# Two transformer layers on one core: an opening loaded and ordered otherwise, and one DVE copy moved in the second attention

## The chip, the core and the metric

The kernel runs on one core of a Trainium2 chip. The metric is the device time of one execution in microseconds (us). An execution is profiled by the hardware, which gives the start and length of each instruction on the engines PE (TensorE), DVE (VectorE), ACT (ScalarE), POOL (GpSimd) and SP (SyncE, which only issues transfers here).

## The reference

Eight sequences of 256 rows and width 256 pass through two layers. All four blocks normalise their input first (layer norm without weights) and add their output to it:

```python
x = x + L0_xattn(layernorm(x), ctx)   # 16 heads of 16, softmax, clip at 1e-12, divided by the sum again, biases
x = x + L0_ffn(layernorm(x))          # silu(gate) * up, then down; inputs AND weights quantized to FP4 in blocks of 16
x = x + L1_xattn(layernorm(x), ctx)   # 16 heads of 64, masked
x = x + L1_ffn(layernorm(x))          # 256 -> 1024 -> 256, piecewise linear GELU, values rounded to 1/256
```

The FP4 step takes the largest absolute value of each block of 16, divides by a sixth of it, rounds to the grid 0, 0.5, 1, 1.5, 2, 3, 4, 6 and multiplies back. It is done on the three weights of L0_ffn (gate and up 704x256, down 256x704) once, and on activations in each group.

## The kernel before

The 2048 rows are worked in four groups of 512 (`GROUPS`, four tiles of 128). All is written out by hand: each engine has its own list of instructions (`@block.sync`, `gpsimd`, `scalar`, `vector`, `tensor`), and semaphores join them. There is no planner. The PSUM has eight banks; the class `Jobs` says which bank each product goes to and how many uses of that bank came before, and from it come the values on which engines wait (`filled` by PE, `drained` by ACT or DVE).

**The passes.** The opening computes layer 0's attention of the first group. The middle of a group is the FP4 FFN of layer 0 and the attention of layer 1 (`fp4_and_layer1`). A crossing is the last FFN of one group, with the attention of layer 0 of the next group. So the order is opening, middle 0, crossing 0, middle 1, ... , middle 3, closing.

**The loads.** SP issues ctx, x, gate, up, down, mask, `wo0`, then the six weights of layer 1 (1 MB each). ACT issues `wk0`, `wv0`, ident, `wq0`, then the small biases `bk0` and `bq0` (L482, four transfers of single floats), `bv0` and others. Before the first heads PE waits for all of it (L1341, L1342).

**The first heads** (`layer0_heads`, on DVE L859, on ACT L573, on PE L1195). 32 units of one head and one sequence go in eight rounds of four. In round r DVE takes the row maxima of four score tiles (L865), then the inverse sums and the normalisation (L870, L873); ACT does the exponentials (L578) and moves transposed probabilities out of PSUM (L511); PE makes scores (L1152), transposes (L1078), the weighted sums (L1175) and a key product of layer 1 (L1063). In this opening alone, DVE also quantizes the FFN weights in six pieces. A piece has a scale half (`scale_piece`, four operations from L731) and, after ACT's `piece_steps` (L571), a round half (`round_piece`, three operations from L747). Pieces 0 and 1 (768 columns) come before the heads, and one half piece of pieces 2 to 5 (768, 768, 704, 704 columns) at the end of each of the eight rounds. From round 3 on PE transposes quantized weights, four blocks a job (`transpose_weights`, L1088), in bank 7, which the key products use as well, and ACT moves each block out by itself (`evacuate_weights`, L499).

**From the heads to the FFN.** DVE adds the first half of the attention's output to x (`sum_half(0)`, L907), normalises, quantizes it, in between does the last `over_sums` (L857), for which PE's second `layer0_out` (L1191) waits, then does the same with the second half. In the opening PE then transposes the three jobs of the down weights and only then makes the first three products for layer 1's values (`VALUES_FIRST`), since the down weights lie where these values go (`big_q`). ACT moves out the down weights and the first values before it makes the steps of the first half (L632), for which DVE waits. In the other groups PE makes two of these products among the last heads, and ACT moves the first of them out there.

**Attention of layer 1** (`fp4_and_layer1`, second part). Eight pairs of heads, four units each. PE's order for a pair p is: transposes of p (L1078), scores of p+2 (L1236, into four banks that the row maxima of the pair before them must have left), weighted sum of p (L1256). DVE's order from pair 2 on is: masked maxima of four units (L951, one unit after the other), inverse sums, copy of the first transposed unit of the pair before (`evacuate_probsT`, L963), copy of a weighted sum (L968). The fourth transpose of a pair goes to the bank that the first one's copy leaves. POOL multiplies the probabilities (L436).

## Time and profile before

| | us |
|---|---|
| runs of the kernel | 982.34, 985.46, 987.91 (median 985.46) |
| the profiled execution | 986.99 |
| its span, first to last instruction | 985.0 |

| engine | busy us | share |
|---|---|---|
| PE | 908.4 | 92% |
| PE weight load | 589.3 | 60% |
| DVE | 697.3 | 71% |
| ACT | 600.6 | 61% |
| POOL | 194.3 | 20% |

The page cuts the span in 40 slices of 24.6 us. The DMA engines are at nine tenths in the first slice and four tenths in the second, and nearly idle afterwards; PE is at three tenths in the first slice, eight in the next three and eight or nine in nearly all others. The device time of an execution is about 2 us more than its span. "Idle before" an instruction is time in which its engine did nothing, and the releaser is what ended it.

### The profile page before, as it was taken

Reading aid. Unit: us, or ns where it says so; the run is one execution under the profiler, and the core shown is the slowest. Engines: PE = TensorE matmul, PEld = TensorE weight load, DVE = VectorE, ACT = ScalarE, POOL = GpSimd, SP = SyncE. Lnnn points to the kernel's source line nnn. Section 1 sums busy time; section 2 is a strip of 40 time slices with the busy share of each in tenths; the row PEclk is TensorE's granted clock in tenths of the full one; section 3 lists DMA queues with packets and bytes.
Section 4 is the critical chain, followed back from the end, with each engine's and each line's share of the span. In section 5 each row is a group of like instructions: output and inputs, shape, how many; then the busy total and the mean of one; then the engine's idle time right before and its main releaser. Section 6 shows DMA issues by size and latency. Waiting matters only on the chain.

```text
span 985.0 us, 16026 instructions
## 1 busy us (share of the span) xinstructions
PE 908.4 (92%) x5508; PEld 589.3 (60%) x5508; DVE 697.3 (71%) x2188; ACT 600.6 (61%) x1675; POOL 194.3 (20%) x307
## 2 busy tenths in 40 slices
PE   3888899999999999999998999999998999999985
PEld 1445565577565556476665656566755556557743
DVE  5799584574798887375498878366488988547358
ACT  2588443793479842696268953398267964379442
POOL 2000000574000000287000000077300000048200
PEclk8899999999999999999999999999999999999989
DMA  9400000000000010000000000000000000000000
GB/s 299 176 1 1 2 26 22 1 1 2 0 1 13 12 27 1 21 2 1 0 1 7 17 28 1 21 2 1 1 1 1 18 7 1 0 1 2 1 1 22
DMA packets 14943, 18.33 MB, mean 19 GB/s; under 512 B 3472, under 2 KB 12048, under 8 KB 14864
## 3 DMA queue, kind: packets, MB, share of 16 engines
q1 hardware_dynamic: 12800, 15.53, 4.8%
q10 hardware_dynamic: 2064, 1.78, 0.6%
q8 instruction: 45, 0.74, 0.3%
q14 instruction: 34, 0.28, 0.1%
HBM read 15.21 MB, written 2.10 MB: 18 GB/s over the span
## 4 chain that ended last, share of the span: by engine, by line
PE 62%; DVE 17%; ACT 12%; issue 4%; SPq 2%; DMA 1%; POOL 0%; POOLq 0%; DVEq 0%; ACTq 0%
PE bank L1063 26%; PE bank L1078 8%; PE bank L1256 5%; PE bank L1325 5%; PE bank L1118 4%; PE bank L1236 4%; ACT ring L578 4%; PE bank L1175 3%; DVE row_max L865 3%; PE bank L1152 3%; ACT ring L511 2%; ACT ring L620 2%; SPq L398 1%; DMA w_s<-w 1%; DVE ring L951 1%
## 5 line engine op out<-in xcount | busy, mean ns | idle before, releaser
L425 POOL TENSOR_TENSOR rstd<-var_eps,minus_half 128x2 f32<-128x2 f32 x32 | 22.7, 714 | 633.6 <-DVE var_eps L780 633.6
L511 ACT ACTIVATE ring<-bank 128x512 f32<-128x512 f32 x224 | 123.2, 609 | 25.7 <-PE bank L1078 24.8
L436 POOL TENSOR_TENSOR ring<-ring,row_inv 128x256 f32<-128x256 f32 x192 | 111.8, 615 | 93.3 <-DVE row_inv L958 93.3
L1078 PE MATMUL bank<-ident_s,ring 128*128 128x128 f32 x768 | 107.4, 281 | 4.8 <-POOL ring L436 2.3
L1078 PEld LDWEIGHTS bank<-ident_s,ring 128*128 128x128 f32 x768 | 83.1, 142 | 42.5 <-issue 20.0
L620 ACT ACTIVATE ring<-ring,row_max 128x256 f32<-128x256 f32 x192 | 95.1, 497 | 15.8 <-DVE row_max L951 15.5
L951 DVE CUSTOM_DVE_ANT_0 ring<-bank,maskbias 128x256 f32<-128x256 f32 x192 | 69.9, 420 | 36.5 <-issue 36.5
L578 ACT ACTIVATE ring<-bank,row_max 128x256 f32<-128x256 f32 x192 | 88.4, 493 | 10.5 <-DVE row_max L865 10.4
L1063 PE MATMUL bank<-ctxT_s,wk_s 128*128 128x512 f32 x160 | 79.1, 620 | 13.9 <-DVE wk_s L1025 7.1
L865 DVE TENSOR_REDUCE row_max<-bank 128x2 f32<-128x512 f32 x128 | 79.3, 681 | 10.0 <-PE bank L1152 9.7
L1063 PE MATMUL bank<-wgu_s,act_s 128*128 128x352 f32 x256 | 78.4, 459 | 0.0
L1063 PE MATMUL bank<-wv_s,ctxT_s 128*128 128x512 f32 (+1 forms) x192 | 74.7, 523 | 0.0
L1118 PE MATMUL bank<-w_s,big_q 128*128 128x256 f32 x256 | 59.3, 383 | 6.2 <-DVE big_q L830 6.2
L1236 PE MATMUL bank<-big_v,big_k 64*128 64x256 f32 x512 | 63.9, 389 | 0.6 <-DVE row_max L951 0.6
L1256 PE MATMUL bank<-ring,big_q 128*64 128x256 f32 x512 | 62.3, 385 | 1.6 <-ACT ring L511 1.6
L1063 PEld LDWEIGHTS bank<-wgu_s,act_s 128*128 128x128 f32 x256 | 47.7, 190 | 25.6 <-issue 1.9
L873 DVE TENSOR_SCALAR ring<-ring,row_inv 128x256 f32<-128x256 f32 x192 | 59.1, 350 | 3.4
L1063 PE MATMUL bank<-act_s,w_s 128*128 128x512 f32 x128 | 58.9, 620 | 2.1 <-ACT ring L505 1.3
L1118 PEld LDWEIGHTS bank<-w_s,big_q 128*128 128x128 f32 x256 | 47.9, 190 | 20.0 <-DVE big_q L830 8.6
L1063 PE MATMUL bank<-act_s,wq_s 128*128 128x512 f32 x128 | 57.0, 598 | 3.1 <-issue 3.1
L1325 PE MATMUL bank<-wo_s,big_c 128*128 128x256 f32 x256 | 56.3, 381 | 0.0
L1236 PEld LDWEIGHTS bank<-big_v,big_k 64*128 64x128 f32 x512 | 47.5, 186 | 14.6 <-issue 10.2
(159 smaller groups left out, 1663.4 us busy)
## 6 DMA issues: line engine op xcount, KB each, us to landing
ctxT_s<-ctxT SPq DMA_DIRECT2D x4, 512.0 KB, 3.6
x_s<-x SPq DMA_DIRECT2D x4, 512.0 KB, 3.9
w_s<-w SPq DMA_DIRECT2D x2, 1024.0 KB, 15.6
out<-act_s SPq DMA_DIRECT2D x16, 128.0 KB, 1.7
wk_s<-wk SPq DMA_DIRECT2D x1, 1024.0 KB, 12.7
wv_s<-wv SPq DMA_DIRECT2D x1, 1024.0 KB, 13.8
wq_s<-wq SPq DMA_DIRECT2D x1, 1024.0 KB, 16.0
wo_s<-wo SPq DMA_DIRECT2D x1, 1024.0 KB, 17.8
```

The lines of the kernel that those rows point to most:

```text
L436: ins = pool.tensor_tensor(probs1[i % PRING1][:, a, :], probs1[i % PRING1][:, a, :], row_inv[:, i, a:a + 1].to_broadcast([P, SEQ]), ALU.mult)
L511: act.activation(probsT[u % TRING][:, :, :].rearrange("p a q -> p (a q)"), psum(at, key)[:], ACT.Copy).then_inc(drain(at, key), 1)
L578: ins = act.activation(probs0[i % PRING0][:, a, :], psum(at, ("s0", i))[:, a * SEQ:(a + 1) * SEQ], ACT.Exp, bias=row_max[:, i, a:a + 1], a ...
L620: ins = act.activation(probs1[i % PRING1][:, a, :], probs1[i % PRING1][:, a, :], ACT.Exp, scale=-1.0, bias=row_max[:, i, a:a + 1], accum_o ...
L865: dve.tensor_reduce(row_max[:, i, :], psum(at, ("s0", i))[:].rearrange("p (a k) -> p a k", a=2), AX_X, ALU.max, negate=True).then_inc(max0, 1)
L951: ins = dve.tensor_tensor_reduce(probs1[i % PRING1][:, a, :], psum(at, ("s1", i))[:, a * SEQ:(a + 1) * SEQ], maskbias[:, 2 * b + a, :], -1 ...
L1063: ins = pe.matmul(dst, lhsT, rhs, start=(n == 0), stop=(n == len(pairs) - 1))
L1078: ins = pe.transpose(psum(at, key)[:, c * SEQ + a * P:c * SEQ + (a + 1) * P], tile[:, a, c * P:(c + 1) * P], ident_s[:])
L1118: ins = pe.matmul(psum(at, key)[:, n * DM:(n + 1) * DM], yT[:, m, t * P:(t + 1) * P], w2_s[:, m, :], start=(m == 0 and n == 0), stop=(m == ...
L1236: ins = pe.matmul(psum(at, key)[:, a * SEQ:(a + 1) * SEQ], q1[rows, p, b * SEQ + a * P:b * SEQ + (a + 1) * P], k1[rows, p, b * SEQ:(b + 1) ...
L1256: ins = pe.matmul(psum(at, key)[DK1 * j:DK1 * (j + 1), b * SEQ:(b + 1) * SEQ], v1[:, 2 * b + c, DK1 * head:DK1 * (head + 1)], probsT[u % T ...
L1325: ins = pe.matmul(psum(at, key)[:, 0:DM], c1[:, p, t * P:(t + 1) * P], wo1_s[:, p, :], start=(p == 0), stop=(p == PAIRS - 1))
```

## The change

1. **Loads.** SP issues x first, then ctx, the four small biases `bk0` and `bq0` (formerly on ACT), then the FFN weights. The mask goes first on ACT's list instead of on SP's. `wv0` comes after `wq0`.
2. **Gate and up as one matrix** of 1408 rows, 11 rows of 128, without padding. Pieces are 768, 768, 768, 512 columns of it, then two of down (704). ACT packs `wk0` (formerly DVE), DVE clears less, and POOL turns the mask into a bias before its first power and adds the output bias to x only when the first row maximum is done.
3. **Order of pieces.** Before the heads: piece 0 and the scale half of piece 1. At the ends of the eight rounds: round 1, scale 2, round 2, scale 3, round 3, scale 4, round 4, scale 5. The last round half follows `sum_half(0)`. ACT's steps come in even rounds, not in odd ones.
4. **One move a job.** A transposed job leaves PSUM in one ACT instruction instead of four, and earlier in the round, on PE as on ACT.
5. **From the heads to the FFN.** The down weights lie in `big_c`. The first group takes the order of the other groups; the three jobs of down are transposed behind the first and the second gate and up products (two and one).
6. **Warm-up.** Four matmuls of zeros at the very start of PE. The opening's transposes of x take banks 2 and 3.
7. **Attention of layer 1, all groups.** From pair 2 on DVE does the first inverse sum and the copy of the transposed unit ahead of the fourth masked maximum.

```diff
-WEIGHTS_AMONG_HEADS = 6
+UP_ROWS = 2 * FF0 // P
+ROWS_A_PIECE = 3
+WEIGHTS_AMONG_HEADS = -(-UP_ROWS // 2)
-PIECE = FC0 * DM // 2
-PIECES_FIRST = 2
+PIECE = ROWS_A_PIECE * DM
...
+            load_group(0)
             load_ctx(0)
-            load_group(0)
+            for src, dst in ((bk0, bk0_s), (bq0, bq0_s)):
+                for half in range(2):
+                    sp.dma_start(dst[64 * half:64 * (half + 1), :], without_padding(src, half), allow_slow_non_contiguous=True).then_inc(keys_loaded, 16)
...
 def evacuate_weights(at, n):
-                for j, (w, r, c) in enumerate(weight_jobs[n]):
-                    src = psum(at, key)[:, j * P:(j + 1) * P]
...
-                    ins = act.activation(dst, src, ACT.Copy)
-                ins.then_inc(drain(at, key), 1)
+                src = psum(at, key)[:, 0:len(job) * P].rearrange("p (c q) -> p c q", c=columns)
...
+                act.activation(dst, src, ACT.Copy).then_inc(drain(at, key), 1)
...
                         for i in (first, first + 1):
                             evacuate_probsT(at, 0, i)
+                        if with_weights and r >= WEIGHTS_FROM:
+                            evacuate_weights(at, r - WEIGHTS_FROM)
...
-                        if with_weights and r >= WEIGHTS_FROM:
-                            evacuate_weights(at, r - WEIGHTS_FROM)
-                        if with_weights and r < ROUNDS0 and r % 2 == 1:
-                            piece_steps(PIECES_FIRST + r // 2)
+                        if with_weights and r >= 2 and r % 2 == 0:
+                            piece_steps(r // 2 + 1)
...
-                        half_piece = scale_piece if r % 2 == 0 else round_piece
-                        half_piece(PIECES_FIRST + r // 2)
+                        half_piece = round_piece if r % 2 == 0 else scale_piece
+                        half_piece(1 + (r + 1) // 2)
...
                 sum_half(0)
+                if g == 0:
+                    round_piece(len(weight_pieces) - 1)
                 ln_normalize(n, 0, res_a, xn)
...
                     masked_maxima(now[2])
+                    if p >= 2:
+                        inverse_sums(now[0])
+                        evacuate_probsT(now[0] - 4)
                     masked_maxima(now[3])
-                    inverse_sums(now[0])
+                    if p < 2:
+                        inverse_sums(now[0])
                     inverse_sums(now[1])
                     if p >= 2:
-                        evacuate_probsT(now[0] - 4)
                         weighted(p - 2)
...
-                    if r > ROUNDS0 and not with_weights:
-                        values(middle_pass(group), *VALUES_FIRST[0])
+                    if r > ROUNDS0:
+                        values(middles[group], *VALUES_FIRST[0])
...
                     if t == 0:
+                        if g == 0:
+                            transpose_weights(at, WEIGHTS_AMONG_HEADS)
+                            transpose_weights(at, WEIGHTS_AMONG_HEADS + 1)
                         pe.wait_ge(rounded, ROUND_OPS * (g * QUANTS + 2))
                         transpose_xn(at, 1, 1, xn)
...
+            pe.wait_ge(consts_set, 4)
+            zeros = v0[:].rearrange("p t i n d -> p (t i n d)")
+            for n in range(WARM_UP):
+                pe.matmul(bank[7][:], zeros[:, 0:P], zeros[:, 0:512], start=True, stop=True)
```

Three places where rows move. The rows are the program's instructions in the order of one engine, equal neighbours counted; line numbers of the change are its own.

PE from the last round of the first heads to the first gate and up products, before (`L1088` are weight transposes, `wv_s` products are layer 1's values):

```order
L1191 MATMUL bank<-wo_s,big_c 128x256 x4
L1078 MATMUL bank<-ident_s,big_k 128x128 x8
L1088 MATMUL bank<-ident_s,act_s 128x128 x4
L1175 MATMUL bank<-ring,v 32x256 x8
L1175 MATMUL bank<-ring,ones_by_head 32x256 x8
L1191 MATMUL bank<-wo_s,big_c 128x256 x4
L1088 MATMUL bank<-ident_s,big_q 128x128 x12
L1063 MATMUL bank<-wv_s,ctxT_s 128x512 x6
L1071 MATMUL bank<-ident_s,act_s 128x128 x4
L1063 MATMUL bank<-wv_s,ctxT_s 128x512 x2
L1063 MATMUL bank<-wgu_s,act_s 128x352 x8
L1071 MATMUL bank<-ident_s,act_s 128x128 x4
```

and now:

```order
L1195 MATMUL bank<-wo_s,big_c 128x256 x4
L1092 MATMUL bank<-ident_s,act_s 128x128 x2
L1082 MATMUL bank<-ident_s,big_k 128x128 x8
L1067 MATMUL bank<-wv_s,ctxT_s 128x512 x2
L1179 MATMUL bank<-ring,v 32x256 x8
L1179 MATMUL bank<-ring,ones_by_head 32x256 x8
L1067 MATMUL bank<-wv_s,ctxT_s 128x512 x2
L1195 MATMUL bank<-wo_s,big_c 128x256 x4
L1067 MATMUL bank<-wv_s,ctxT_s 128x512 x2
L1075 MATMUL bank<-ident_s,act_s 128x128 x4
L1067 MATMUL bank<-wv_s,ctxT_s 128x512 x2
L1067 MATMUL bank<-wgu_s,act_s 128x352 x8
```

Three products for the values stand around the second `layer0_out` now, and the twelve transposes of down no longer lie between it and the FFN.

ACT in a round of the first heads (round 7), before (`L578` exponentials, `L571` steps of a piece, `L585` the inverse of a sum):

```order
L537 ACTIVATE big_v<-bank 128x512
L511 ACTIVATE ring<-bank 128x512 x2
L585 ACTIVATE big_c<-bank,two 128x256
L511 ACTIVATE ring<-bank 128x512 x2
L499 ACTIVATE wgu_s<-bank 128x128 x4
L571 ACTIVATE big_q<-big_q 128x704
L578 ACTIVATE ring,row_sum<-bank,row_max 128x256 x4
L578 ACTIVATE big_k,row_sum<-bank,row_max 128x256 x4
```

and now:

```order
L538 ACTIVATE big_v<-bank 128x512
L512 ACTIVATE ring<-bank 128x512 x2
L501 ACTIVATE wgu_s<-bank 128x2x256
L586 ACTIVATE big_c<-bank,two 128x256
L512 ACTIVATE ring<-bank 128x512 x2
L579 ACTIVATE ring,row_sum<-bank,row_max 128x256 x4
L579 ACTIVATE big_k,row_sum<-bank,row_max 128x256 x4
```

The job leaves in one instruction and ahead of the last two probabilities, and no steps stand ahead of the exponentials in this round.

DVE in the attention of layer 1, pair 3 of any group, from the fourth masked maximum's neighbourhood on, before:

```order
L951 ISA row_max 128x1
L948 MEMSET holder 128x1
L951 ISA act_s,row_max<-bank,maskbias 128x256
L951 ISA row_max 128x1
L951 ISA act_s,row_max<-bank,maskbias 128x256
L951 ISA row_max 128x1
L958 RECIPROCAL row_inv<-row_sum 128x2 x2
L963 COPY ring<-bank 128x512
L968 COPY big_c<-bank 128x512
L958 RECIPROCAL row_inv<-row_sum 128x2
```

and now:

```order
L957 ISA act_s,row_max<-bank,maskbias 128x256
L957 ISA row_max 128x1
L964 RECIPROCAL row_inv<-row_sum 128x2
L969 COPY ring<-bank 128x512
L954 MEMSET holder 128x1
L957 ISA act_s,row_max<-bank,maskbias 128x256
L957 ISA row_max 128x1
L957 ISA act_s,row_max<-bank,maskbias 128x256
L957 ISA row_max 128x1
L964 RECIPROCAL row_inv<-row_sum 128x2
L974 COPY big_c<-bank 128x512
L964 RECIPROCAL row_inv<-row_sum 128x2
```

The copy of the transposed unit (`COPY ring`) now precedes the fourth unit's masked maximum (its two `ISA act_s` rows), the copy of the weighted sum still follows it.

## Rows read from the trace of the kernel before

**Rows 1.** The page of the profile, its head: span and instructions.

```profile
span 985.0 us, 16026 instructions
```

**Rows 2.** Windows: stretch, its us, busy (xcount) by engine, PEclk, DMA share, GB/s.

```profile
40.00:42.00 2.00, 2.00 (x7) 1.20 (x6) 1.90 (x4) 0.60 (x1) 0.00 (x0) 0.50 0.00 0
84.00:92.00 8.00, 7.02 (x71) 4.27 (x72) 7.79 (x20) 6.89 (x26) 0.00 (x0) 1.00 0.01 4
111.00:113.00 2.00, 2.00 (x9) 1.70 (x8) 0.00 (x0) 0.10 (x1) 0.00 (x0) 0.50 0.00 0
```

**Rows 3.** Timeline of the DMA queues: start us, us, engine line op out<-in xcount.

```profile
4.85 3.78 ACTq L482 DMA_DIRECT2D bq_s<-bq  x2
...
16.55 10.35 SPq L398 DMA_DIRECT2D w_s<-w  x2
```

**Rows 4.** Timeline of PE, after the last weights: idle before it <-releaser in brackets.

```profile
38.34 2.90 PE L1063 MATMUL bank<-ctxT_s,wk_s 128*128 128x512 f32 x4 [2.05 <-DMA w_s<-w]
...
44.79 1.88 PE L1063 MATMUL bank<-ctxT_s,wk_s 128*128 128x512 f32 x4
```

**Rows 5.** Timeline of DVE, rounds 1 to 7 of the first heads.

```profile
43.95 2.48 DVE L865 TENSOR_REDUCE row_max<-bank 128x2 f32<-128x512 f32 x4 [1.73 <-PE bank L1152]
...
58.93 0.95 DVE L731 TENSOR_REDUCE block_max<-act_s 128x48 f32<-128x768 f32 x1
...
61.49 2.48 DVE L865 TENSOR_REDUCE row_max<-bank 128x2 f32<-128x512 f32 x4
...
69.97 2.48 DVE L865 TENSOR_REDUCE row_max<-bank 128x2 f32<-128x512 f32 x4
...
77.66 2.48 DVE L865 TENSOR_REDUCE row_max<-bank 128x2 f32<-128x512 f32 x4
...
84.14 0.89 DVE L747 SCALAR_TENSOR_TENSOR big_q<-big_q 128x704 f32<-128x704 f32 x1
...
86.80 2.47 DVE L865 TENSOR_REDUCE row_max<-bank 128x2 f32<-128x512 f32 x4
...
94.49 2.47 DVE L865 TENSOR_REDUCE row_max<-bank 128x2 f32<-128x512 f32 x4
```

**Rows 6.** Timeline of DVE, first group, from the heads to the FFN.

```profile
103.56 0.68 DVE L907 TENSOR_TENSOR res_a<-bank,x_s 128x512 f32<-128x512 f32 x1
...
109.06 0.42 DVE L857 TENSOR_TENSOR big_c<-bank,big_c 128x256 f32<-128x256 f32 x1
...
117.47 0.69 DVE L747 SCALAR_TENSOR_TENSOR act_s<-ring,act_s 128x512 f32<-128x512 f32 x1 [7.99 <-ACT ring L632]
```

**Rows 7.** Timeline of PE, the same stretch.

```profile
109.53 2.48 PE L1191 MATMUL bank<-wo_s,big_c 128*128 128x256 f32 x8 [3.41 <-DVE big_c L857]
...
128.47 4.90 PE L1063 MATMUL bank<-wgu_s,act_s 128*128 128x352 f32 x16
```

**Rows 8.** Timeline of DVE, second group, the same place.

```profile
341.87 0.69 DVE L907 TENSOR_TENSOR res_a<-bank,x_s 128x512 f32<-128x512 f32 x1 [1.47 <-PE bank L1191]
...
344.64 0.73 DVE L785 TENSOR_SCALAR act_s<-res_a,moments,rstd 128x256 f32<-128x256 f32 x2 [0.81 <-POOL rstd L425]
```

**Rows 9.** Timeline of PE, second group, the same place.

```profile
359.12 4.90 PE L1063 MATMUL bank<-wgu_s,act_s 128*128 128x352 f32 x16
```

**Rows 10.** Timeline of DVE, attention of layer 1, first group.

```profile
187.24 0.08 DVE L951 DVE_READ_ACCUMULATOR2_ANT row_max<- 128x1 f32 x1
...
198.10 0.69 DVE L963 COPY ring<-bank 128x512 f32<-128x512 f32 x1 [0.24 <-PE bank L1078]
```

**Rows 11.** Timeline of PE, the same stretch.

```profile
187.47 2.00 PE L1236 MATMUL bank<-big_v,big_k 64*128 64x256 f32 x16 [0.16 <-DVE row_max L951]
...
193.04 0.63 PE L1078 MATMUL bank<-ident_s,act_s 128*128 128x128 f32 x4 [0.24 <-DVE ring L963]
...
197.40 2.16 PE L1078 MATMUL bank<-ident_s,ring 128*128 128x128 f32 x16
199.49 1.78 PE L1236 MATMUL bank<-big_v,big_k 64*128 64x256 f32 x14
```

More of the change, by code:

```diff
@@ L49 @@
 FIRST_SCORES_AFTER = 4
+WARM_UP = 4
 FINISH_AT = range(2, 2 + TILES)
@@ L75, with __init__ @@
 class Pass:
-    def __init__(self, jobs, ahead, again, turn):
-        self.jobs, self.ahead, self.again, self.turn = jobs, ahead, again, turn
+    def __init__(self, jobs, ahead):
+        self.jobs, self.ahead = jobs, ahead
     def count(self, key, done):
         bank, n = self.jobs.place[key]
-        return self.turn * self.again[bank] + (self.ahead[bank] + n + done)
+        return self.ahead[bank] + n + done
 def jobs_layer0(with_last_layer):
@@ L131, in jobs_last_out, with jobs_middle @@
         jobs.add(("o2", h), 6 + h)
[L134 to L142 removed]
+def jobs_middle(with_weights):
     jobs = Jobs()
@@ L1261, in fp4_and_layer1 @@
             def fp4_and_layer1(at, g, next_at):
-                for t, n in VALUES_FIRST[2 if g > 0 else 0:]:
+                for t, n in VALUES_FIRST[2:]:
                     values(at, t, n)
@@ L1370 @@
+            last_hidden(closing_pass, last * 4 + 3, False)
+            last_out(closing_pass, last, range(FC1))
 def kernel(**inputs):
```

253 lines of the change are left out of this document (122 added, 131 removed).

## The prediction

> **What bounds the kernel now.** I read the page first: the span is 985.0 us [rows 1], and PE is the engine with the most work in it. The profiled execution took 986.99 us, 1.53 above the median of 985.46; sums are made against 986.99 and then carried to the median. About 0.5% (4.9 us) is what a measurement of this kernel can tell from no change.
>
> PE has little idle time, so I looked for the stretches in which something else ends last. There are four, all touched by the change.
>
> First, the loads. PE begins the first heads at 38.34, after 2.05 us of idleness ended by the last weights, and then runs four key matmuls in 2.90 us where the next round takes 1.88 [rows 4]. The windows show why: the granted clock is 0.50 at 40 to 42 us [rows 2], the lower level, 1.2 GHz, though PE had been idle for 2 us only.
>
> Second, the first heads. From 43.95 to 103.56 DVE works almost without a pause [rows 5, 6]: the row maxima of round 1 start at 43.95, those of rounds 3 to 7 at 61.49, 69.97, 77.66, 86.80 and 94.49, so rounds 1 and 2 last 17.54 us together and rounds 3 to 7 last 8.48, 7.69, 9.14, 7.69 and 9.07. From 84 to 92 us DVE is busy for 7.79 of 8, PE for 7.02 [rows 2], so PE's work hides behind DVE's.
>
> Third, the way to the FFN. DVE starts the first sum at 103.56 and PE the second set of gate and up products at 128.47, 24.91 us later [rows 6, 7]. In the second group, with the order that the change brings to the first, it is 341.87 to 359.12, 17.25 us [rows 8, 9]. The difference is DVE's 7.99 us of waiting for ACT's steps [rows 6].
>
> Fourth, the attention of layer 1. PE is dense there: transposes at 197.40, scores at 199.49 [rows 11]. DVE's copy of the first transposed unit waits 0.24 us for PE [rows 10], so DVE is ahead of it.
>
> **Part by part.**
>
> *Loads, packing, warm-up, masks: 0.* They make the opening's queries and scores earlier, but the first heads still wait for the last weights at 38.34 [rows 4], and the bytes are the same. If that cover were gone, each us of this part would count. Between -1 and +1: the order of transfers may shift the last landing by some tenths.
>
> *PE's clock at the start of the heads: +0.75.* With the opening done earlier, PE stands idle for longer before 38.34, so I expect the low clock from the first matmul. Four key matmuls then cost twice 1.88 = 3.8 us instead of 2.90, and the scores behind them come some tenths later or earlier with the moment at which the clock rises. Bounds 0 (as now) and +2 (transposes and scores at the low clock too).
>
> *Rounds 1 to 7: -3.7.* Seven half pieces stand there before and after. A 768 column scale half is 61.49-58.93 = 2.56 [rows 5]; two of its four operations shrink from 0.95 by some 0.07 with 704 columns, so 2.40. A 704 round half is 86.80-84.14 = 2.66; the 768 one, three operations of 0.95 instead of 0.89, some 2.86. By these slopes (0.16 and 0.20 a 64 columns) halves of 512 columns are 1.92 and 2.06. Before: 2.86, 2.56, 2.86, 2.40, 2.66, 2.40, 2.66 = 18.40. Now scale 2, round 2, scale 3, round 3, scale 4, round 4, scale 5: 2.56, 2.86, 1.92, 2.06, 2.40, 2.66, 2.40 = 16.86. That is -1.5. The rest is pace. Round 5 is 9.14 although round 3, with a half 0.20 longer, is 8.48: its exponentials start late, since ACT has the four moves of the job and the piece's steps ahead of them, so DVE's normalisations follow ACT's pace. That is 0.86; in round 7 the same reckoning gives 0.8, and in round 1, where steps stand before the exponentials too, I take 0.5. The change takes the steps out of the odd rounds and makes one move of four: -2.2. PE is not the next bound: 7.02 of 8 us are some 7.1 to 7.3 a round, and DVE's shortest round would be 7.69-2.40+2.06 = 7.35. Bounds: -1 if the pace stays and PE or ACT bounds the two short rounds, -4.5.
>
> *One move a job and bank 7 free earlier: 0 beyond that.* PE's wait for ACT in bank 7, about a us a round, is hidden by DVE; with DVE shorter by less than that it stays hidden.
>
> *To the FFN: -2.9.* From DVE's first sum, the second group needs 17.25 us [rows 8, 9]. The first now adds a round half of 2.66 behind the sum, of which 0.81 lies in the wait for POOL [rows 8]: 1.85. `over_sums` and so PE's second output move by this, too. Eight transposes of down lie ahead of the second gate and up products: 16 transposes take 2.16 [rows 11], so 1.0, of which 0.1 is slack. Four more come after them: 0.5. Sum 17.25+1.85+0.9+0.5 = 20.5 against 24.91: -4.4. PE's pause before the second output is 3.41 now [rows 7], and behind it the clock is 0.50 at 111 to 113 [rows 2]. After the change I work out 8.0 us (109.06 less 103.56, plus 1.85 and the copy) less some 5.5 us of work (two value products of about 1.88 each, as long as the key products [rows 4], and a weighted sum): a pause of 2.5 us, longer than the one of 2.05 after which the clock was low at 40 us. So I charge 1.5 us for half a clock over 3 us. Bounds: -4.9 (no fall) and -1.5.
>
> *Attention of layer 1: +1.6.* In pair 2 PE's fourth transposes wait 0.24 for the copy [rows 11]; the earlier copy removes this, and the scores then wait for the later maximum, so 0.1 remains as gain a group. In pairs 3 to 6 DVE now waits for PE until 198.10 [rows 10], copies (next instruction 0.60 later), then does the fourth maximum (0.70 and 0.08 for the accumulator), so it ends at 199.48. Rows give the latency: DVE's maximum ended at 187.24+0.08 = 187.32, PE's scores began at 187.47, having waited 0.16 [rows 10, 11]. So scores that begin at 199.49 now begin at about 199.62, 0.13 late, and PE has nothing else to do. Four pairs lose 0.52, less 0.11: 0.41 a group, 1.6 in four. Queued behind DVE's wait are the fourth unit's exponentials, which ACT needs later anyway, and a weighted sum's copy with over a us to spare. Bounds: -1 (the 0.24 in four groups) and +4.
>
> Sum: 0.75 - 3.7 - 2.9 + 1.6 = -4.25: 986.99 - 4.25 = 982.7 against the profiled execution, 985.46 - 4.25 = 981.2 on the median's scale, that of all times below.
>
> **The rivals.**
>
> *A, clock and copy cost nothing.* For it: the 2 us pause is near the edge at which the clock fell, and the 0.13 us is a difference of two inferred times. Then the terms 0.75, 1.5 and 1.6 go: 981.2 - 3.9 = 977.3. TensorE: Matmul & The Clock Gate in the Trainium skill, in its Part 1 on the HAM clock gate, says that the ramp penalty is below 1% of a typical span and need not be modelled in detail; by that alone the two clock terms drop, and the sum would be 979.0. Windows at 0.50 [rows 2] speak against leaving them out, since they lie on PE's path.
>
> *B, the rounds don't give.* PE and ACT take over as bound in the rounds, at 7.3 us and more of work each, and only the first us is gained: 981.2 + 2.7 = 983.9. For it: DVE's margin over PE is small once pieces shrink.
>
> *C, slower: SP's issue.* The four bias transfers stand ahead of 8 MB of weights on SP. Two of them took 3.78 us to issue on ACT [rows 3]; four would take up to 7.6. It decides once SP's issuing, not the transfers, sets the last landing. Then PE starts at 38.3 + 7.6, and the time is 981.2 + 7.6 = 988.8. Against it: SP's last two issues took 10.35 us [rows 3], much longer than an issue needs, so SP is held up by full queues and has that much slack. With the copy at its upper bound too it would be 991.
>
> **How the numbers follow.** Forecast 0.47, A 0.27, B 0.17, C 0.09. The time is the forecast's, 981.2. The range of 8 in 10 goes from 976.0 (A, with the rounds at their lower bound) to 987.0 (B with the attention's upper bound); most of C and a tail of A lie outside. Faster by over 0.5% means under 980.5: A entire and somewhat under half of the forecast's spread, 0.27 + 0.20 = 0.47. Slower by over 0.5% means over 990.4: the worse part of C and mishaps in the attention, 0.07. The rest is 0.46.
>
> **What would show it.** Right: PE's first key product at 38 +-1 with 3.4 us or more for four matmuls; row maxima of rounds 5 and 7 some 8.0 us from the next, with no steps ahead; first sum near 100.6 and second gate and up products 20 to 22 us behind it, without an 8 us wait of DVE; a window of clock 0.50 after PE's second output; PE's scores waiting about 0.1 for DVE's `row_max` in pairs 3 to 6 of each group. Wrong: last weights landing after 40 (C); PE or ACT ending DVE's waits in the rounds (B); clock 1.00 throughout behind the first heads, or no wait ahead of the scores (A). If the period of a pair grows by more than 0.3 us, the copy's price was mistaken, and the sign may be.

## The result, and the profile after

The changed kernel takes 981.03 us (median of 14 runs, 979.25 to 983.03) beside 984.90 of the kernel before (14 runs, 982.34 to 987.91): ratio 0.996, 95% interval 0.9945 to 0.9974. It is 0.4% faster, inside what was called no change. Medians fall by 3.87; forecast was a fall of 4.25, to 981.2. The profiled execution took 983.00 us (its span 980.7), 3.99 below that of before; it is at the slow end of the 14 runs, which matters below.

The total came out nearly as worked out, but not its terms. Each stretch is read from the same four places as before.

**Start of the heads.** Timeline of PE of the changed kernel (start us, us, engine, line, operation, output and input, count, idle before and what ended it), and windows of the same stretch (start:end, sum, then busy time of PE, PEld, DVE, ACT and POOL, then granted clock):

```profile
31.03 3.72 PE L1067 MATMUL bank<-wv_s,ctxT_s 128*128 128x256 f32 x16
38.42 3.75 PE L1067 MATMUL bank<-ctxT_s,wk_s 128*128 128x512 f32 x4 [3.67 <-DMA w_s<-w]
41.97 1.92 PE L1082 MATMUL bank<-ident_s,ring 128*128 128x128 f32 x8
43.81 1.38 PE L1156 MATMUL bank<-big_k 32*128 32x256 f32 x16
```

```profile
38.00:40.00 2.00, 1.58 (x2) 0.84 (x3) 1.93 (x3) 0.00 (x0) 0.00 (x0) 0.50 0.04 8
40.00:42.00 2.00, 2.00 (x4) 0.60 (x3) 0.96 (x1) 0.00 (x0) 0.00 (x0) 0.50 0.00 0
42.00:44.00 2.00, 2.00 (x13) 1.67 (x15) 0.00 (x0) 1.27 (x3) 0.00 (x0) 0.50 0.00 0
44.00:46.00 2.00, 2.00 (x24) 1.60 (x25) 0.78 (x2) 0.69 (x2) 0.00 (x0) 0.91 0.00 0
```

The last weights land at 38.42, as before [rows 4]. PE now comes to them after 3.67 us of idleness instead of 2.05, and the four key matmuls cost 3.75, the first round's transposes 1.92 and its scores 1.38, all at 1.2 GHz or partly so.

**Rounds.** Timeline of DVE, from the row maxima of round 1 to the first sum and on to the steps of the first half:

```profile
45.22 2.48 DVE L869 TENSOR_REDUCE row_max<-bank 128x2 f32<-128x512 f32 x4 [4.26 <-PE bank L1156]
...
53.88 2.48 DVE L869 TENSOR_REDUCE row_max<-bank 128x2 f32<-128x512 f32 x4
...
62.10 2.48 DVE L869 TENSOR_REDUCE row_max<-bank 128x2 f32<-128x512 f32 x4
...
69.64 2.47 DVE L869 TENSOR_REDUCE row_max<-bank 128x2 f32<-128x512 f32 x4
72.65 0.17 DVE L874 RECIPROCAL row_inv<-row_sum 128x2 f32<-128x2 f32 x1 [0.53 <-ACT ring L579]
...
78.17 2.47 DVE L869 TENSOR_REDUCE row_max<-bank 128x2 f32<-128x512 f32 x4
...
86.19 2.47 DVE L869 TENSOR_REDUCE row_max<-bank 128x2 f32<-128x512 f32 x4
...
95.00 2.48 DVE L869 TENSOR_REDUCE row_max<-bank 128x2 f32<-128x512 f32 x4
...
103.03 0.68 DVE L911 TENSOR_TENSOR res_a<-bank,x_s 128x512 f32<-128x512 f32 x1
...
111.23 0.69 DVE L752 SCALAR_TENSOR_TENSOR act_s<-ring,act_s 128x512 f32<-128x512 f32 x1 [0.42 <-ACT ring L632]
```

The differences of these starts, beside those of [rows 5, 6] (the start of round 2 before is 53.64) and, for later, those of experiment `e4_steps_after_exps`:

```
round      1     2     3     4     5     6     7    sum
before   9.69  7.85  8.48  7.69  9.14  7.69  9.07  59.61
after    8.66  8.22  7.54  8.53  8.02  8.81  8.03  57.81
e4       8.67  8.14  7.54  8.02  8.02  8.13  8.02  56.54
```

The odd rounds gained about 1 us each. Rounds 4 and 6, which were the short ones, have become the long ones, and the 0.53 us wait for an exponential in round 4 says on which engine to look. Timeline of ACT in round 4 of the changed kernel:

```profile
69.62 0.60 ACT L501 ACTIVATE wgu_s<-bank 128x512 f32<-128x512 f32 x1 [1.01 <-PE bank L1092]
70.11 1.08 ACT L512 ACTIVATE ring<-bank 128x512 f32<-128x512 f32 x2
71.07 0.64 ACT L572 ACTIVATE big_q<-act_s 128x512 f32<-128x512 f32 x1
71.58 0.49 ACT L579 ACTIVATE ring<-bank,row_max 128x256 f32<-128x256 f32 x1
```

ACT waits 1.01 us for PE's weight job, evacuates two units, does the piece's steps, and only at 71.58 begins exponentials whose maxima DVE has been making since 69.64.

**To the FFN.** Timeline of PE behind the first output:

```profile
110.86 1.99 PE L1195 MATMUL bank<-wo_s,big_c 128*128 128x256 f32 x8 [1.73 <-DVE big_c L861]
...
121.30 1.04 PE L1092 MATMUL bank<-ident_s,big_c 128*128 128x128 f32 x8
122.17 0.60 PE L1075 MATMUL bank<-ident_s,act_s 128*128 128x128 f32 x4
122.61 4.90 PE L1067 MATMUL bank<-wgu_s,act_s 128*128 128x352 f32 x16
```

From the first sum to the second gate and up products it is 122.61 - 103.03 = 19.58 us, before 24.91 [rows 6, 7]. DVE's wait of 7.99 is 0.42. The pause ahead of the second output is 1.73, before 3.41, and the output takes 1.99, before 2.48: the granted clock is 1.00 in every window from 100 to 120.

**Attention of layer 1.** PE and then DVE, pairs 3 and 4 of the first group (PE's last row is cut by the end of the window):

```profile
191.48 2.16 PE L1082 MATMUL bank<-ident_s,ring 128*128 128x128 f32 x16
193.70 2.00 PE L1238 MATMUL bank<-big_v,big_k 64*128 64x256 f32 x16
...
199.74 2.00 PE L1238 MATMUL bank<-big_v,big_k 64*128 64x256 f32 x16
...
205.77 0.49 PE L1238 MATMUL bank<-big_v,big_k 64*128 64x256 f32 x2
```

```profile
192.17 0.69 DVE L969 COPY ring<-bank 128x512 f32<-128x512 f32 x1 [1.03 <-PE bank L1082]
```

Scores begin 2.22 us after the transposes, before 2.09 [rows 11], and the pairs are 6.04 and 6.03 us apart. The 0.24 us wait in pair 2 [rows 11] is gone. A group, from one group's first query product of layer 1 to the next's, is 231.08 us, before 230.65.

**Where the lead stands.** The changed kernel is ahead of the one before by 0.53 us at the first sum, 5.84 at the first query products of layer 1, 4.53 at those of the last group, and 4.36 at the end of the last matmul.

### The profile page after: what moved, and what is told of

Its sections match the earlier page's. It is cut to its first block, busy times and chain, and to the rows that moved or that the text cites. A ratio compares the mean times of both kernels' runs of the same rounds, so it can differ in the third digit from the quotient of the medians.

```text
span 980.7 us, 16011 instructions
## 1 busy us (share of the span) xinstructions
PE 910.0 (93%) x5514; PEld 592.2 (60%) x5514; DVE 693.0 (71%) x2185; ACT 598.5 (61%) x1649; POOL 194.2 (20%) x307
## 4 chain that ended last, share of the span: by engine, by line
PE 63%; DVE 18%; ACT 10%; issue 4%; SPq 3%; DMA 1%; POOL 0%; POOLq 0%; DVEq 0%
PE bank L1067 26%; PE bank L1082 8%; PE bank L1258 6%; PE bank L1238 5%; PE bank L1332 5%; PE bank L1122 4%; ACT ring L579 4%; DVE row_max L869 3%; PE bank L1179 3%; PE bank L1156 2%; ACT ring L512 2%; ACT ring L620 1%; SPq L404 1%; DMA w_s<-w 1%; PE bank L1304 1%
## 5 line engine op out<-in xcount | busy, mean ns | idle before, releaser
L1238 PEld LDWEIGHTS bank<-big_v,big_k 64*128 64x128 f32 x512 | 50.7, 186 | 14.2 <-issue 12.0
```

Of the source, the lines that this page charges most:

```text
L1238: ins = pe.matmul(psum(at, key)[:, a * SEQ:(a + 1) * SEQ], q1[rows, p, b * SEQ + a * P:b * SEQ + (a + 1) * P], k1[rows, p, b * SEQ:(b + 1) ...
```

## The experiments

All are edits of the changed kernel unless said otherwise. Each ran on one chip with the kernel before; "ratio" is to that, so 0.996 is where the changed kernel stands. The changed kernel itself was not run again beside them. The kernel before had medians of 986.74 us beside `e1` to `e4`, 985.94 beside `e5`, `e6`, `e8` and `e9`, 985.96 beside the others and 984.90 beside the change, so a difference between two medians of this document is uncertain by a us or more. What an edit is worth is read from the traces.

### The order of the copy in layer 1

`e1_old_copy_order` puts the old order back:

```diff
                     masked_maxima(now[2])
-                    if p >= 2:
-                        inverse_sums(now[0])
-                        evacuate_probsT(now[0] - 4)
                     masked_maxima(now[3])
-                    if p < 2:
-                        inverse_sums(now[0])
+                    inverse_sums(now[0])
                     inverse_sums(now[1])
                     if p >= 2:
+                        evacuate_probsT(now[0] - 4)
                         weighted(p - 2)
```

> The changed kernel with DVE's order in the attention of layer 1 put back (item 7 of the change undone, all else kept). Theory (the copy ahead of the fourth maximum makes PE's scores late in pairs 3 to 6): a pair's period falls from 6.03 to 5.90 us, PE's scores begin 2.09 behind the transposes instead of 2.22, PE's fourth transposes of pair 1 wait 0.24 again, and the time is 1.8 us below the changed kernel. Rival (the 0.13 us are an effect of the inferred wait and nothing is lost): the period stays at 6.03 and the time is within 0.5 us of the changed kernel.

Measured: 979.77 us (978.98 to 980.41), ratio 0.9947 (0.9929 to 0.9966). A group is 230.62 us again. The median is 1.26 us below the changed kernel's, where 1.8 was expected; the interval includes 0.996. `e2_copy_order_alone` makes item 7 of the change alone in the kernel before.

> The kernel before with item 7 of the change alone. Theory: slower than before by 1.6 to 1.9 us, period of a pair 6.03 instead of 5.90. Rival (nothing is lost, or the 0.24 us saved in one pair a group is the whole effect): same or faster by 1 us.

Measured: 987.49 us (985.82 to 989.18), ratio 1.0021 (1.0007 to 1.0036), which is 0.7 to 3.5 us slower, a group 231.09 us. `e5_copy_order_pair2_only` keeps the early copy in pair 2 alone:

```diff
-                    if p >= 2:
+                    if p == 2:
                         inverse_sums(now[0])
                         evacuate_probsT(now[0] - 4)
                     masked_maxima(now[3])
-                    if p < 2:
+                    if p != 2:
                         inverse_sums(now[0])
                     inverse_sums(now[1])
+                    if p > 2:
+                        evacuate_probsT(now[0] - 4)
```

> The changed kernel with the early copy of the transposed unit in pair 2 alone, and the old order in pairs 3 to 7. Theory 1 (the copy costs by the wait for PE's transposes, once a pair, and pays only where the 0.24 us wait stood): the pairs from 3 on start 5.90 us apart again instead of 6.03, the 0.24 us wait stays away in pair 2, and a group is 0.45 to 0.6 us shorter than in the changed kernel: 1.8 to 2.3 us in four groups, and 0 to 0.4 us better than the changed kernel with the whole copy order undone. Rival (the two orders differ only by what the clock did in one profile): pair period unchanged, time within 0.5 us of the changed kernel.

Measured: 978.78 us (976.85 to 979.92), ratio 0.9928 (0.9911 to 0.9945); three successive scores start at 184.63, 190.53 and 196.42, so 5.90 and 5.89 apart, and a group 230.56 us.

So the new order costs 0.43 to 0.47 us a group, with or without the rest of the change. It gains 0.06 a group over the old one where it is used in pair 2 alone and loses about 0.13 in each of four later pairs. The group's gain of 0.52 over the changed kernel was in the expected span; the 3.0 us by which `e5` already led at the first query products of layer 1 (157.72 for 160.75) have nothing to do with this edit, as the next experiment shows.

### PE's clock at the start of the heads

`e3_warm_before_heads` fills the pause ahead of the last weights with matmuls whose result nobody reads:

```diff
                 layer0_values(opening_pass, t)
+            pe.wait_ge(*is_drained(opening_pass, ("v0", 2)))
+            for n in range(4):
+                pe.matmul(bank[6][:], wk0_s[:, 0, 0:P], ctxT_s[:, 0, :], start=True, stop=True)
             pe.wait_ge(rest_loaded, 16 * 5)
```

> The changed kernel with four more key matmuls on PE, into a bank that nobody reads any more, in the 3.7 us in which it waits for the last weights. Theory (the low clock behind that pause costs the start of the heads 2.3 us: row maxima of round 1 at 45.22 where full clock would give 42.9): clock 1.00 from 38 to 46 us, four key matmuls in 1.9 instead of 3.75, first row maxima of round 1 by 43.0, and the time 2 us lower. Rival (DVE's half piece, which ends at 40.9, or ACT's moves bound the start): maxima by 43 too but the first sum only 1 us earlier or less. Second rival (the clock rises no sooner whatever PE does): nothing changes, or the extra work ends after the weights have landed and costs up to 1 us.

Measured: 978.98 us (976.89 to 980.27), ratio 0.9939 (0.9917 to 0.9962). Timeline of PE:

```profile
33.45 3.70 PE L1355 MATMUL bank<-ctxT_s,wk_s 128*128 128x512 f32 x8
38.29 1.96 PE L1067 MATMUL bank<-ctxT_s,wk_s 128*128 128x512 f32 x4 [1.13 <-issue]
...
41.05 1.15 PE L1156 MATMUL bank<-big_k 32*128 32x256 f32 x16
```

The clock is 1.00 in every window from 36 to 48 us, the key products take 1.96 instead of 3.75, and round 1's row maxima start at 42.21 instead of 45.22: the fall cost 3.0 us in the profiled execution of the changed kernel. The medians differ by 2.05 only, which fits what the other traces show: this execution is the dearest of them. In `e5`, which has no filling, the low clock came earlier; one of its windows and its key products:

```profile
32.00:34.00 2.00, 2.00 (x6) 1.55 (x6) 2.00 (x4) 1.95 (x9) 1.91 (x1) 0.50 1.05 377
```

```profile
38.25 1.96 PE L1069 MATMUL bank<-ctxT_s,wk_s 128*128 128x512 f32 x4 [1.75 <-DMA w_s<-w]
```

PE was computing the values there (they took 5.35 us instead of 3.72), and ahead of the weights it lost nothing. The eight traces with the changed opening and no filling have round 1's row maxima at 42.62 to 45.22, 44.44 on average, the three with filling at 42.04 to 42.21. So the fall is worth 0.4 to 3.0 us here, by the execution, and 2.3 on average.

### The loads

`e7_loads_undone` puts the bias transfers back on ACT's queue and takes the warm-up away:

```diff
             load_ctx(0)
-            for src, dst in ((bk0, bk0_s), (bq0, bq0_s)):
-                for half in range(2):
-                    sp.dma_start(dst[64 * half:64 * (half + 1), :], without_padding(src, half), ...
...
             act.dma_start(wv0_s[:], columns_first(wv0)).then_inc(values_loaded, 16)
+            for src, dst in ((bk0, bk0_s), (bq0, bq0_s)):
+                for half in range(2):
+                    act.dma_start(dst[64 * half:64 * (half + 1), :], without_padding(src, half), ...
...
-WARM_UP = 4
+WARM_UP = 0
```

> The changed kernel with the four bias transfers back on ACT's queue, behind the value weights, and without the warm-up matmuls; x still loads first. The prediction's step (loads and warm-up are worth nothing, since the first heads wait for the last weights): PE's first key product of the heads at 38.2 to 38.6 as in the changed kernel, time within 1 us of it (980 to 982). Rival C turned round (SP's issue of these transfers holds the weights up): first key product 0.5 to 4 us earlier and the time lower by as much. Third: ACT's work on the queries is late by its longer issues, so that the opening, not the weights, ends last: first key product after 39.

Measured: 983.83 us (982.25 to 984.90), ratio 0.9979 (0.9964 to 0.9994). The third case held. Timeline of PE:

```profile
28.57 5.37 PE L1066 MATMUL bank<-ring,wq_s 128*128 128x512 f32 x8 [4.63 <-ACT ring L505]
...
36.86 3.72 PE L1066 MATMUL bank<-wv_s,ctxT_s 128*128 128x256 f32 x16
41.29 1.95 PE L1066 MATMUL bank<-ctxT_s,wk_s 128*128 128x512 f32 x4 [0.71 <-DVE v L854]
```

The queries come at 28.57 instead of 21.64, the values end at 40.6, and the heads wait for them (a copy of DVE) and no longer for the weights: 41.29 instead of 38.42. Of these 2.87 us only 1.49 are left at round 1's row maxima (46.71 for 45.22), since the clock is up in this execution when PE gets there. ACT's queue says where the time went: the packing of `wk0` stands behind ACT's own transfers and starts at 16.23 instead of 8.12, and the move of the first keys, which needs the biases, waits 7.98 us until they land at 26.09 (19.17 in the changed kernel). The missing warm-up shows too, as the first key products take 6.11 us instead of 3.70, but they end at 23.07, before the biases land. So the order of the transfers made the difference, not the warm-up. This edit is not the opening of the kernel before, which loaded the value weights ahead of the queries' and ended its values at 36.3. What it shows is that the loads are not free in themselves: with this queue on ACT the opening ends behind the weights. On SP the four transfers cost nothing, since the last weights still land at 38.42.

### The rounds

`e4_steps_after_exps` moves the piece's steps behind the exponentials of the same round:

```diff
-                        if with_weights and r >= 2 and r % 2 == 0:
-                            piece_steps(r // 2 + 1)
                     if r < ROUNDS0:
                         for i in round_units0(r):
...
                             exponentials(i)
+                    if with_weights and r >= 2 and r % 2 == 0:
+                        piece_steps(r // 2 + 1)
```

> The changed kernel with ACT's steps of a piece behind the exponentials of their round instead of ahead of them. Theory (in rounds 4 and 6, 8.53 and 8.81 us, DVE's normalisations follow ACT's exponentials, which start 1.9 us behind the first row maximum because a weight job and the steps stand ahead of them): the exponentials start by 1.3 us behind it, rounds 4 and 6 take 7.4 to 7.8 and 8.0 to 8.2, and the first sum comes 1.2 to 1.8 us earlier. Rival (PE's chain from the last sums' product through weighted sum, transposes, scores and weight job bounds those rounds): they shrink by less than 0.5 in all. Rival 2: steps behind the exponentials make DVE's round half wait in the same round, and nothing is gained.

Measured: 980.68 us (977.77 to 981.99), ratio 0.9948 (0.9932 to 0.9963). Rounds 4 and 6 are 8.02 and 8.13 instead of 8.53 and 8.81 (table above) and the seven rounds 1.27 us shorter. ACT in round 4 of this kernel:

```profile
69.37 0.60 ACT L501 ACTIVATE wgu_s<-bank 128x512 f32<-128x512 f32 x1 [1.01 <-PE bank L1092]
69.87 1.08 ACT L512 ACTIVATE ring<-bank 128x512 f32<-128x512 f32 x2
70.82 0.49 ACT L579 ACTIVATE ring<-bank,row_max 128x256 f32<-128x256 f32 x1
...
74.42 0.69 ACT L572 ACTIVATE big_q<-act_s 128x512 f32<-128x512 f32 x1
```

The exponentials start 0.5 us sooner relative to the evacuations and the steps are hidden behind them. Round 4 did not come down to the 7.4 to 7.8 us of the expectation. The windows of this kernel over rounds 4 and 6:

```profile
70.00:78.00 8.00, 8.00 (x76) 4.97 (x75) 7.49 (x20) 7.98 (x26) 0.00 (x0) 1.00 0.01 2
86.00:94.00 8.00, 8.00 (x75) 4.83 (x74) 7.69 (x20) 8.00 (x26) 0.00 (x0) 1.00 0.01 4
```

PE and ACT are busy throughout in both, DVE is not. So behind the steps the even rounds are bound by PE and ACT, as rival B had it; which of the two would give way first no run tells. The medians do not resolve the 1.27: the two differ by 0.35, and their ratios' intervals overlap.

`e12_four_moves_a_job` undoes the one evacuation a job:

```diff
-                act.activation(dst, src, ACT.Copy).then_inc(drain(at, key), 1)
+                for k in range(columns):
+                    for j in range(rows):
...
+                        ins = act.activation(dst, src[:, k, j * P:(j + 1) * P], ACT.Copy)
+                ins.then_inc(drain(at, key), 1)
```

> The changed kernel with a weight job drained by four moves of 128 columns again, nothing else; the steps stay where the change put them. Four moves take ACT some 0.8 us (twelve took 2.42 in the kernel before), one takes 0.5. Theory 1 (of the rounds only those with a piece's steps, 4 and 6, are on ACT's chain): those two become 0.3 us longer each, 8.8 and 9.1 us, the others stay at 8.0; together 0.6 us. The prediction's step (every round's pace goes with ACT's moves): five rounds longer by 0.3, 1.5 us in all. Rival (the moves are hidden): no round changes.

Measured: 981.12 us (980.12 to 981.57), ratio 0.996 (0.9943 to 0.9977). Rounds 4, 5 and 6 are 8.70, 8.03 and 8.98: 0.17 longer in the rounds with steps, nothing in round 5. The single move is worth about 0.35 us in all, half of theory 1 and a quarter of what every round's pace would give.

### The way to the FFN

`e6_down_jobs_behind_heads` puts the three weight jobs of down back ahead of the FFN, on both engines:

```diff
                 for t, n in VALUES_FIRST[2:]:
...
+                if g == 0:
+                    for n in range(3):
+                        transpose_weights(at, WEIGHTS_AMONG_HEADS + n)
...
+                if g == 0:
+                    for n in range(3):
+                        evacuate_weights(at, WEIGHTS_AMONG_HEADS + n)
                 for h in range(HALVES):
                     steps(xn_halves[h], g * QUANTS + h)
```

(PE's and ACT's part; the same calls are taken out of the FFN's first two tiles.)

> The changed kernel with its three weight jobs of down (twelve transposes on PE, three evacuations on ACT) put back ahead of the FFN's first steps; value products, pieces and all else as changed. Theory 1 (the 5.3 us of the way to the FFN come from taking these jobs out of ACT's queue, where the steps of the first half stood behind them): DVE's wait for ACT's steps behind its first sum grows from 0.42 us to 3 to 6 us, the second gate and up products come 24 to 26 us behind the first sum instead of 19.6, and the time rises by 3.5 to 5.5 us. Rival (they come from the value product and its evacuation that went among the heads, or from fewer, wider evacuations): 1 us of wait at most, 19.6 to 21 us, and the time rises by 0 to 1.5 us.

Measured: 984.52 us (983.33 to 985.66), ratio 0.9986 (0.9975 to 0.9997). PE, DVE and ACT of this kernel:

```profile
109.48 1.99 PE L1191 MATMUL bank<-wo_s,big_c 128*128 128x256 f32 x8 [1.73 <-DVE big_c L857]
111.31 1.47 PE L1088 MATMUL bank<-ident_s,big_c 128*128 128x128 f32 x12
```

```profile
114.12 0.69 DVE L748 SCALAR_TENSOR_TENSOR act_s<-ring,act_s 128x512 f32<-128x512 f32 x1 [4.70 <-ACT ring L630]
```

```profile
112.00 1.57 ACT L499 ACTIVATE wd_s<-bank 128x512 f32<-128x512 f32 x3 [5.63 <-PE bank L1088]
113.45 0.64 ACT L630 ACTIVATE ring<-act_s 128x512 f32<-128x512 f32 x1
```

The steps at 113.45 stand in ACT's queue behind evacuations that wait for PE's transposes, which stand behind the second output, which waits for DVE. DVE's wait is 4.70 us, and the way to the second gate and up products is 125.12 - 101.64 = 23.48 us, 3.90 more than after the change. Theory 1 has the mechanism and the wait right; the 23.48 us lie just under its 24 to 26. What is left of the 5.33 us is 1.43: before, the output took 2.48 and the twelve transposes 2.70, here 1.99 and 1.47, which is the low clock of [rows 2], 1.72 us.

`e10_longer_pause` tests that clock by itself:

```diff
-                values(middles[group], *VALUES_FIRST[1])
+                if not with_weights:
+                    values(middles[group], *VALUES_FIRST[1])
                 layer0_out(at, 1)
+                if with_weights:
+                    values(middles[group], *VALUES_FIRST[1])
```

> The changed kernel with the second value product of the first group moved from ahead of the second output product to behind it, so that PE's pause ahead of that output grows from 1.73 us to about 3.6. Theory 1 (as the prediction charged, a long enough pause ahead of the output brings the low clock): granted clock 0.50 in one or two windows between 110 and 116 us, the gate and up products 1.9 us later by the moved product and 1 to 1.5 more by the clock. Rival (the clock does not fall here whatever the pause, because a good part of 100 to 110 us is busy): 1.00 throughout, 1.9 us later at most.

Measured in a single run: 985.25 us. PE and the windows:

```profile
110.45 2.96 PE L1195 MATMUL bank<-wo_s,big_c 128*128 128x256 f32 x8 [3.65 <-DVE big_c L861]
```

```profile
110.00:112.00 2.00, 1.55 (x6) 1.30 (x7) 1.54 (x4) 0.63 (x1) 0.00 (x0) 0.83 0.00 0
112.00:114.00 2.00, 2.00 (x5) 1.27 (x4) 1.48 (x3) 0.00 (x0) 0.00 (x0) 0.50 0.00 0
114.00:116.00 2.00, 2.00 (x5) 0.91 (x4) 1.30 (x7) 0.11 (x1) 0.51 (x1) 0.81 0.00 0
```

From the first sum to the query products of layer 1 it is 61.15 us for 57.72: 3.43, the moved product's 1.88 and 1.55 for the clock. One value product ahead of the output instead of behind it is thus worth nearly twice its own length.

### The last pause, and all together

One stretch lies in none of the four parts: the end. Before PE's last transposes of layer 1 there is a pause of 2.57 us, and behind it the clock is low. PE of the changed kernel:

```profile
935.57 1.12 PE L1075 MATMUL bank<-ident_s,act_s 128*128 128x128 f32 x4 [2.57 <-DVE act_s L789]
937.42 16.27 PE L1067 MATMUL bank<-act_s,w_s 128*128 128x512 f32 x32 [0.73 <-issue]
```

`e8_tail_filled` fills this pause:

```diff
                 for h in range(HALVES):
+                    if h == 1 and not with_layer0:
+                        wait_free(at, ("f", 0))
+                        for n in range(5):
+                            pe.matmul(bank[0][:], w1_s[:, 0, 0:P], wq1_s[:, 0, 0:512], start=True, stop=True)
                     pe.wait_ge(xn_ready, ln * TILES + 2 * h + 2)
```

> The changed kernel with five matmuls of 512 columns, whose result nobody reads, on PE in the 2.57 us pause before the last transposes of layer 1's last hidden layer; nothing else. Theory 1 (the clock falls to 1.2 GHz because of this pause and costs what the 32 products behind it lose): granted clock 1.00 throughout 930 to 950 us, the 32 products in 14.9 to 15.6 us instead of 16.27, the time 0.8 to 1.6 us lower, and the runs closer to each other. Rival (the clock falls for another reason, such as the end of the long product run before it): windows of 0.50 stay, time within 0.5 us.

Measured: 980.73 us (979.92 to 982.12), ratio 0.995 (0.9932 to 0.9968). The clock stays at 1.00 and the 32 products take 13.97 us, but the five fillings took 4.46, 1.9 more than the pause. From the first transposes to the end of the 32 products it is 20.04 us for 21.29, a net 1.25, which the medians (0.3 apart) do not show.

`e9_combined` has this, the fillings of `e3`, the steps of `e4` and the copy of `e5`.

> The changed kernel with all four edits: early copy in pair 2 alone, four filling matmuls before the first heads, steps of the pieces behind the exponentials, and five filling matmuls in the last pause. If the four are independent, as theory 1 has it, the profile gives 2.0 (copy), 3.0 (clock at the heads' start), 1.2 (steps) and 1.0 (tail): 7.2 us below the changed kernel, 973 to 975.5 us. Rival (they cover the same waits, or the fast ends are met by the clock or by ACT elsewhere): 976 to 979 us.

Measured: 975.29 us (974.77 to 976.75), ratio 0.9896 (0.9878 to 0.9913), inside the 973 to 975.5 that independent gains would give. `e11_combined_3_fillers` has three fillings at the end instead of five.

> The combined kernel with three instead of five filling matmuls in the last pause: five took 4.46 us, 1.9 more than the pause of 2.57 us. Theory 1 (clock stays up as long as the pause is mostly filled): three take 2.7 us, windows 930 to 950 us stay at 1.00, the last transposes come some 1.6 us earlier, time 973 to 974.5. Rival (what is left of the pause is enough for the clock to fall, or the transposes wait for the norm anyway): within 0.5 us of the combined kernel's 975.3.

Measured: 973.96 us (973.61 to 974.10), ratio 0.9882 (0.986 to 0.9905). This is the best version, 1.2% under the kernel before and 7.1 us under the changed one. PE at the end:

```profile
926.44 2.74 PE L1107 MATMUL bank<-wq_s,w_s 128*128 128x512 f32 x6
929.17 0.66 PE L1077 MATMUL bank<-ident_s,act_s 128*128 128x128 f32 x4
930.56 13.97 PE L1069 MATMUL bank<-act_s,w_s 128*128 128x512 f32 x32 [0.73 <-issue]
```

Nothing idles between 926.44 and the transposes, and the stretch from the first transposes (926.00) to the end of the 32 products is now 18.53 us. In the eleven traces in which the pause is unfilled it is 19.93 to 21.61, 20.77 on average, and 21.29 in the changed kernel's. Against the profile of the changed kernel `e11` leads by 4.3 us at the first query products of layer 1 (clock 3.0, steps 1.3), by 1.55 more over three groups (copy), and by 3.3 more to the last matmul.

## Why the prediction was right or wrong

**Loads: 0.** Right, with its reason: the last weights landed at 38.42 instead of 38.34. What it saves sits in front of those weights as idleness.

**Clock at the start: +0.75.** The key products cost 3.75 as worked out (3.8), but transposes and scores were slow too, so the profile shows +1.27 at round 1's row maxima. Over the executions it is a spread, from -1.3 to +1.3 against the one profile of the kernel before, and 0.75 is well inside it.

**Rounds: -3.7.** This is the step that failed: -1.80 was measured. The odd rounds did what was said of them, and rounds 5 and 7 are 8.0 us. Where the halves are taken at the 1.5 worked out, the odd rounds gave 2.4 beyond them. What failed is the sentence "The change takes the steps out of the odd rounds and makes one move of four: -2.2." It counted the steps as gone. They are moved to the even rounds, where they stand ahead of the exponentials just as they did in the odd ones, and ACT is late there already because it waits for PE's weight job. The pieces alone would give rounds 2, 4 and 6 by -0.30, +0.34 and -0.26 (gain positive); they gave -0.37, -0.84 and -1.12, together 2.1 us less. `e4` gets 1.27 of it back. The rest lies in rounds 4 and 6 too (0.67 and 0.18 us), where the exponentials still start 1.42 and 0.94 us behind the row maxima and PE and ACT are busy throughout. ACT's wait of 1.01 us for the weight job may be the cause, or PE's own work in those rounds; no run takes either away. The single move, for which I had given no price of its own, is worth 0.35.

**To the FFN: -2.9.** -5.33 was measured. The term for the order, -4.4, was short by 0.9: of eight transposes of down only 0.4 us lies in the way (122.17 less 121.7, where the half is ready), not 0.9, and the four that come later lie behind the place to which I reckoned. The charge of +1.5 for the clock did not fall due. I worked out a pause of 2.5 us, it is 1.73, and the clock stays up; `e10` shows that a pause of 3.65 would have cost 1.55, so the price was right and the pause was not. `e6` splits the gain: 3.90 for taking the weight jobs out from ahead of the FFN, on PE and in ACT's queue; the rest, 1.43, is put down to the clock that no longer falls, by the lengths of the rows.

**Attention: +1.6.** +0.43 to +0.47 a group in place of 0.41, so 1.8 in all. The 0.13 us of a maximum's end put behind PE's transposes is what the rows show, and `e1`, `e2` and `e5` confirm term and sign.

**The sum.** -4.25 forecast; -4.36 at the last matmul of the two traces, -3.99 between the two profiled times and -3.87 between the medians. By the traces the rounds gave 1.9 too little and the start cost 0.5 more, the way to the FFN gave 2.4 more, attention cost 0.2 more, and the stretch with the last clock fall happened to be 0.3 shorter. The closeness of the total is luck: it rests on two errors of about 2 us that cancel.

**The rivals.** A had the clock behind the second output right, the clock at the start and the copy wrong. Filling two pauses took 3.0 us and 2.8 us off the path of the changed kernel's profiled execution, 5.8 of 981, or 0.6%; over all traces on record it is 2.3 and 2.2 us on average. TensorE: Matmul & The Clock Gate in the Trainium skill, Part 1 on the HAM clock gate, puts the ramp penalty below 1% of a kernel's span; by size the traces agree. What filling two pauses gave is nonetheless about as much as the whole change brought. B had the right place and the wrong size: the rounds gave 1.8, not 1, and its sign, ACT ending DVE's waits in the rounds, is there in rounds 4 and 6 (0.53 and 0.21 us). C did not happen.

## What to carry to other kernels

When work leaves one round for another, price it where it lands, with what already ends the waits there; a step that is removed from one critical queue and put into the same place of its neighbour is not removed. A queue is as late as its latest entry's source: the largest gain here came from taking three evacuations, which waited two engines deep, out from ahead of a short step. And look at each pause of PE on the path for what the clock does behind it; a few matmuls of no use, sized to the pause and not beyond it, were worth about as much here (4.5 us on average over the traces, 5.8 against the profiled execution) as the whole change (4.4).

## What the runs showed of the hardware

**The low clock behind a pause comes at a different moment in each execution.** In eight profiled executions of kernels with the changed opening and no filling, round 1's row maxima start at 42.62, 43.82, 44.29, 44.76, 44.87, 44.92, 45.05 and 45.22; with filling at 42.04, 42.18 and 42.21. In the first of the eight the low stretch lay at 31 to 35 us, in the last at 38 to 44, though PE's work was the same. TensorE: Matmul & The Clock Gate, Part 1, in the Trainium skill says that the same kernel shows different numbers of slow matmuls from run to run. The eight traces, of kernels with the same opening, agree, with a spread of 2.6 us.

**Part of the spread between runs goes with the clock.** Of the 18 runs of the kernel before beside `e11`, the six below 983.3 us have a mean granted clock of 0.990 to 0.992, the five above 986.9 one of 0.986 to 0.988. That filling narrows the spread is not shown: the five runs of `e11` lie within 0.5 us and the 14 of the changed kernel within 3.8, but the five of `e9`, with both pauses filled, lie within 2.0 and the seven of `e1`, with neither, within 1.5.

**Which pauses brought a fall.** The last pause of 2.57 us brought a fall in every one of the eleven profiled kernels in which it is unfilled (mean clock 0.89 or 0.94 from 920 to 950 us) and in none of the three in which it is filled. Pauses of 2.05 us [rows 4] and 3.41 us [rows 7] brought one as well, those of 1.73 us in the changed kernel and in `e6` did not. The length alone does not settle it: PE pauses 1.84 us ahead of the first scores in all eight traces with the changed opening and no filling, and in `e5` alone the low stretch, from 31 us on, followed that pause.

**A matmul of these kernels stands in the rows as two.** Five fillings are ten rows and took 4.46 us, three are six and took 2.74.
